# First attention: scores of two units on alternating row groups, exponential read from PSUM, block copies on GpSimd

## The diff under test

The scores of two units (same tile, neighbouring row groups) are issued together: both masks first, then the 16 matmuls, alternating between the two units and with that between the row groups. Queries are negated (by the rotation tables and the mask), so that VectorE takes the minimum, and ScalarE reads the scores from PSUM and writes exp(min - x), in four pieces of 128 columns with a bias each; the subtraction on VectorE is gone. All four block copies are made by GpSimd, ahead of head 6 instead of two ahead of head 7. ScalarE makes its two fused copies (4 and 5) behind the first two exponentials, and the orders of TensorE, ScalarE and VectorE are changed to match; the copy of the transposed memory query (mem_turned) comes behind the last exponential instead of ahead of it.

```diff
--- before.py
+++ after.py
@@ -33,7 +33,7 @@
 SC = float(1.0 / np.sqrt(L1D))
 NEG = -1.0e30
 RSQRT_BITS = 1597463007.0
-HEADS_BEFORE_KEYS = 7
+HEADS_BEFORE_KEYS = 6
 KEEP_WARM = 9
 WHOLE = 2
 SPLIT_BEFORE = 7
@@ -393,25 +393,28 @@
         turn_heads(1)
         fuse_qk(5)
 
-        def score(u):
-
-            t, r = score_unit(u)
-            rows = slice(32 * r, 32 * r + 32)
-            if u == 0:
+        def score_pair(p):
+
+            t = p // 2
+            if p == 0:
                 e.wait_ge(*at("qt", 1))
                 e.wait_ge(*at("kt", 1))
                 e.wait_ge(*at("maskb"))
                 e.wait_ge(*at("gsl", 1))
-            if u >= 4:
-                e.wait_ge(*at("sub", u - 4))
-            b = bank[u % 4]
-            x.matmul(b, identb[:, :], MB[:, t, :].unsqueeze(1).to_broadcast([128, 4, KEYS]), start=True, stop=False,
-                     skip_group_check=True)
+            if p >= 2:
+                e.wait_ge(*at("exp", 2 * p - 3))
+            units = (2 * p, 2 * p + 1)
+            for u in units:
+                x.matmul(bank[u % 4], identb[:, :], MB[:, t, :].unsqueeze(1).to_broadcast([128, 4, KEYS]), start=True, stop=False,
+                         skip_group_check=True)
             for f in range(4):
-                for q, keys in ((0, KT[rows, f, t, 0:3:2, :]), (64, KT[rows, f, t, 0:2, :])):
-                    p = x.matmul(b[q:q + 64, f * KEYS:(f + 1) * KEYS], QT[rows, f, t * 128 + q:t * 128 + q + 64], keys, start=False,
-                                 stop=f == 3, skip_group_check=True)
-            p.then_inc(*mark("score", u))
+                for q, blocks in ((0, slice(0, 3, 2)), (64, slice(0, 2))):
+                    for u in units:
+                        r = score_unit(u)[1]
+                        rows = slice(32 * r, 32 * r + 32)
+                        o = x.matmul(bank[u % 4][q:q + 64, f * KEYS:(f + 1) * KEYS], QT[rows, f, t * 128 + q:t * 128 + q + 64],
+                                     KT[rows, f, t, blocks, :], start=False, stop=f == 3, skip_group_check=True)
+            o.then_inc(*mark("score", p))
 
         def turn_probs(u):
             e.wait_ge(*at("exp", u))
@@ -439,7 +442,7 @@
 
             e.wait_ge(*at("wn", 4 * t + 3))
             if t == 0:
-                e.wait_ge(*at("sub", 5))
+                e.wait_ge(*at("exp", 5))
             else:
                 e.wait_ge(*at("memt", 0))
                 e.wait_ge(*at("att", 0))
@@ -452,7 +455,7 @@
 
             e.wait_ge(*at("memt", t))
             if t == 0:
-                e.wait_ge(*at("sub", 6 + s))
+                e.wait_ge(*at("exp", 6 + s))
             else:
                 e.wait_ge(*at("mema", 0, s))
             for i in range(4):
@@ -481,16 +484,16 @@
                              start=k == 0, stop=k == 1, skip_group_check=True)
             p.then_inc(*mark("wo", t))
 
-        for u in range(8):
-            if u >= 3:
-                turn_probs(u - 3)
-            score(u)
-            if u < 2:
-                fuse_vo(4 + u)
-            if u >= 3:
-                weigh(u - 3)
-
-        turn_probs(5)
+        score_pair(0)
+        score_pair(1)
+        fuse_vo(4)
+        fuse_vo(5)
+        turn_probs(0)
+        for u in range(1, 6):
+            turn_probs(u)
+            if u in (1, 3):
+                score_pair(u // 2 + 2)
+            weigh(u - 1)
         turn_attended(0)
         turn_probs(6)
         weigh(5)
@@ -797,7 +800,7 @@
         for t in range(NT):
             turn_copy(0, t, small("nw")[:, 0:1])
         e.wait_ge(*at("sm2"))
-        x.copy(MB[:, :, :].rearrange("p t k -> p (t k)"), small("mask")).then_inc(*mark("maskb"))
+        x.activation(MB[:, :, :].rearrange("p t k -> p (t k)"), small("mask"), ACT.Copy, scale=-1.0).then_inc(*mark("maskb"))
         for t in range(NT):
             pa, pv = bank[2 * t], bank[2 * t + 1]
             e.wait_ge(*at("proj", t, 0))
@@ -843,17 +846,13 @@
             e.wait_ge(*at("q2", t))
             x.activation(VK[t][:, :, 16:32], Q2[t][:, 16:32, 0:16], ACT.Copy, scale=gq[:, t:t + 1]).then_inc(*mark("vk", t))
 
-        e.wait_ge(*at("vk", 1))
-        e.wait_ge(*at("vkone"))
-        e.wait_ge(*at("rot", 1))
-        x.copy(VKX[0][0:64, :, :], VK[0][0:64, :, :])
-        x.copy(VKX[0][64:128, :, :], VK[1][64:128, :, :]).then_inc(*mark("vkxA", 0))
-        S.value["vkx", 0] = at("vkxA", 0)
-        fused(4)
-
         def exps(u):
-            e.wait_ge(*at("sub", u))
-            x.activation(P[u % 3][:, :, :], P[u % 3][:, :, :], ACT.Exp).then_inc(*mark("exp", u))
+            e.wait_ge(*at("least", u))
+            if u >= 3:
+                e.wait_ge(*at("tp", u - 3))
+            for i in range(4):
+                p = x.activation(P[u % 3][:, i, :], bank[u % 4][:, i * KEYS:(i + 1) * KEYS], ACT.Exp, bias=mx[:, u, i:i + 1], scale=-1.0)
+            p.then_inc(*mark("exp", u))
 
         def probs_turned(u):
             e.wait_ge(*at("tp", u))
@@ -862,11 +861,12 @@
             x.copy(PTd[u % 2][:, :], bank[4 + u % 2][:, :]).then_inc(*mark("ptd", u))
 
         exps(0)
+        exps(1)
+        fused(4)
         fused(5)
-        for u in range(2, 8):
-            if u >= 3:
-                probs_turned(u - 3)
-            exps(u - 1)
+        for u in range(5):
+            probs_turned(u)
+            exps(u + 2)
 
         def mem_turned(t):
             e.wait_ge(*at("tatt", t, 0))
@@ -910,8 +910,8 @@
                 *mark("cdA", t))
 
         probs_turned(5)
+        exps(7)
         mem_turned(0)
-        exps(7)
         probs_turned(6)
         mem_silu(0, 0)
         probs_turned(7)
@@ -1069,7 +1069,7 @@
         e.wait_ge(*at("sm2"))
         cosv = small("cos").rearrange("p (t d) -> p t d", t=NT)
         sinv = small("sin").rearrange("p (t d) -> p t d", t=NT)
-        for s, f, name in ((0, DH ** -0.5, "qs"), (1, 1.0, "ks")):
+        for s, f, name in ((0, -DH ** -0.5, "qs"), (1, 1.0, "ks")):
             sc = small(name)
             x.scalar_tensor_tensor(out=CT[:, :, s, :], in0=cosv, scalar=f, in1=sc.unsqueeze(1).to_broadcast([128, NT, 16]),
                                    op0=ALU.mult, op1=ALU.mult)
@@ -1163,16 +1163,10 @@
         e.wait_ge(*at("gt"))
         x.scalar_tensor_tensor(out=gq[:, :], in0=gt[:, :], scalar=1.0, in1=small("dk"), op0=ALU.add, op1=ALU.mult).then_inc(*mark("gq"))
 
-        def softmax(u):
-
-            e.wait_ge(*at("score", u))
-            v = bank[u % 4].rearrange("p (i n) -> p i n", i=4)
-            x.tensor_reduce(mx[:, u, :], v, AX_X, ALU.max).then_inc(*mark("dv"))
-            e.wait_ge(*now("dv"))
-            if u >= 3:
-                e.wait_ge(*at("tp", u - 3))
-            x.tensor_tensor(P[u % 3][:, :, :], v, mx[:, u, :].unsqueeze(2).to_broadcast([128, 4, KEYS]), ALU.subtract).then_inc(
-                *mark("sub", u))
+        def least(u):
+
+            e.wait_ge(*at("score", u // 2))
+            x.tensor_reduce(mx[:, u, :], bank[u % 4].rearrange("p (i n) -> p i n", i=4), AX_X, ALU.min).then_inc(*mark("least", u))
 
         def weighed(u):
 
@@ -1186,10 +1180,15 @@
             x.tensor_tensor(av, v[:, :, 0:16], r, ALU.mult)
             x.scalar_tensor_tensor(out=am, in0=v[:, :, 16:32], scalar=small("dq")[:, t:t + 1], in1=r, op0=ALU.mult, op1=ALU.mult).then_inc(*mark("wn", u))
 
-        for u in range(8):
-            softmax(u)
-            if u >= 3:
-                weighed(u - 3)
+        for u in range(6):
+            least(u)
+        weighed(0)
+        weighed(1)
+        least(6)
+        weighed(2)
+        least(7)
+        weighed(3)
+        weighed(4)
 
         def attended(t):
             e.wait_ge(*at("tatt", t, 1))
@@ -1443,11 +1442,14 @@
             if h == HEADS_BEFORE_KEYS:
 
                 e.wait_ge(*at("vk", 1))
+                e.wait_ge(*at("rot", 1))
+                for t in range(NT):
+                    e.wait_ge(*now("bt"))
+                    x.tensor_copy(VKX[t][0:64, :, :], VK[t][0:64, :, :]).then_inc(*mark("bt"))
+                    e.wait_ge(*now("bt"))
+                    x.tensor_copy(VKX[t][64:128, :, :], VK[1 - t][64:128, :, :]).then_inc(*mark("bt"))
+                    S.value["vkx", t] = now("bt")
                 e.wait_ge(*now("bt"))
-                x.tensor_copy(VKX[1][0:64, :, :], VK[1][0:64, :, :]).then_inc(*mark("bt"))
-                e.wait_ge(*now("bt"))
-                x.tensor_copy(VKX[1][64:128, :, :], VK[0][64:128, :, :]).then_inc(*mark("vkx", 1))
-                e.wait_ge(*at("vkx", 1))
             e.wait_ge(*at(f"w_fuse{h // 4}"))
             _, _, _, bv, wo = head_ops(h)
             to = btmp[h % 2] if h else bacc
```

## What the kernel has to compute

```python
q, k = apply_rope(rms_norm(q, q_scale), rms_norm(k, k_scale), S, Dh)
gamma = sigmoid(silu(h @ gg_w1) @ gg_w2)
scores = einsum('bhqd,bhkd->bhqk', q, k) * scale          # masked to 0 <= rel < 64
w = softmax(scores, axis=-1)
q_mem = einsum('bhqk,bhkd->bhqd', w * decay * gamma, k)
attn_out = einsum('bhqk,bhkd->bhqd', w, v) @ w_o
phi = silu(q_mem @ mem_w1)
mem_out = (phi + phi ** 2) @ mem_w2
x = x + attn_out * sigmoid(mem_out)
y = rms_norm(x, norm2_w)
x = x + silu(y @ ffn_w1) * (y @ ffn_w3) @ ffn_w2
```

## Where the time went without the edit

| | |
|---|---|
| time, median of 3 runs | 162.01 us |
| profiled execution | span 159.7 us on the slowest core (157.8 to 159.7 us) |
| TensorE matmul | busy 147.8 us, 93% |
| TensorE weight load | busy 123.3 us, 77% |
| VectorE / ScalarE / GpSimd | 86.5 / 66.6 / 69.8 us |
| chain that ended last | PE 76%, DVE 7%, DMA 5%, ACT 3%, POOL 3% |
| granted TensorE clock | full in every fortieth of this core's span |

### Its profile

The page is one execution under the profiler, slowest core; times in us unless marked ns, Lnnn a source line. Parts: engine busy times, 40 slices in busy tenths (PEclk is TensorE's granted clock), DMA queues, the critical chain, the costliest instruction groups (busy, mean ns, idle before and its releaser), DMA issues.

```text
span 159.7 us, 3066 instructions; the slowest of 8 cores (157.8 to 159.7 us)
## 1 busy us (share of the span) xinstructions
PE 147.8 (93%) x1165; PEld 123.3 (77%) x1165; DVE 86.5 (54%) x249; ACT 66.6 (42%) x189; POOL 69.8 (44%) x96
## 2 busy tenths in 40 slices
PE   7649996999999999999999899799998899999993
PEld 7325675577789899999998797577757699999981
DVE  2515999677873344333346647566534669851201
ACT  3213754955365124231113654756860641333230
POOL 1700889999900004030002115999801049998000
PEclk9999999999999999999999999999999999999999
DMA  4999999999989800000008995620000000000000
GB/s 71 226 297 302 344 331 332 332 339 312 334 271 318 328 16 0 0 0 4 0 0 260 298 313 218 215 85 0 0 2 0 4 0 0 0 4 0 0 0 33
DMA packets 4622, 22.31 MB, mean 140 GB/s; under 512 B 640, under 2 KB 1152, under 8 KB 2944
## 3 DMA queue, kind: packets, MB, share of 16 engines
q1 hardware_dynamic: 4608, 22.13, 43.2%
HBM read 21.99 MB, written 0.13 MB: 139 GB/s over the span
## 4 chain that ended last, share of the span: by engine, by line
PE 76%; DVE 7%; DMA 5%; ACT 3%; POOL 3%; issue 2%; SPq 1%; ACTq 0%; DVEq 0%
PE ps L740 10%; PE ps L525 7%; PE ps L760 7%; PE ps L412 5%; DMA w_qkv<-in_w 5%; PE ps L462 5%; PE ps L470 4%; PE ps L534 3%; PE ps L682 3%; PE ps L434 3%; PE ps L421 3%; PE ps L688 3%; PE ps L661 3%; PE ps L647 3%; PE ps L625 2%
## 5 line engine op out<-in xcount | busy, mean ns | idle before, releaser
L1412 POOL TENSOR_TENSOR rs<-ve,negh 128x1 f32<-128x1 f32 x11 | 6.6, 607 | 53.9 <-DVE ve L1041 27.0
L1005 ACT ACTIVATE SG<-ps 128x176 f32<-128x176 f32 x18 | 5.7, 318 | 16.1 <-PE ps L740 16.0
L760 PE MATMUL ps<-fuse_place,QT 128*128 128x256 f32 (+1 forms) x50 | 12.2, 381 | 0.1
L1399 DVE SCALAR_TENSOR_TENSOR rope_place<-SG,cw,ps 128x176 f32<-128x176 f32 x16 | 6.1, 393 | 10.8 <-ACT SG L1005 10.8
L1457 POOL TENSOR_TENSOR bacc<-bacc,btmp 128x256 f32<-128x256 f32 x15 | 11.3, 753 | 1.3
L525 PEld LDWEIGHTS ps<-HT,mlp_place 128*128 128x128 f32 x96 | 11.0, 192 | 0.1
L525 PE MATMUL ps<-HT,mlp_place 128*128 128x128 f32 x96 | 11.0, 275 | 0.0
L972 ACT ACTIVATE P<-ps,l1m 128x256 f32<-128x256 f32 x16 | 7.4, 470 | 6.6 <-DVE l1m L1331 6.6
L760 PEld LDWEIGHTS ps<-fuse_place,QT 128*128 128x128 f32 (+1 forms) x50 | 9.0, 190 | 1.4 <-ACT QT L1020 0.5
L370 PE MATMUL ps<-w_qkv,HT 128*128 128x512 f32 (+1 forms) x16 | 7.4, 627 | 2.8 <-DMA w_qkv<-in_w 2.8
L412 PE MATMUL ps<-KT,QT 32*64 32x128 f32 x128 | 8.7, 274 | 0.0
(11 more groups left out here) (267 smaller groups left out, 400.0 us busy)
## 6 DMA issues: line engine op xcount, KB each, us to landing
fuse_place<-in_w SPq DMA_DIRECT2D x4, 1158.0 KB, 16.3
mlp_place<-in_w SPq DMA_DIRECT2D x4, 1056.0 KB, 12.0
mlp_place<-in_w SPq DMA_DIRECT2D x3, 768.0 KB, 27.5
mlp_place<-in_w SPq DMA_DIRECT2D x4, 512.0 KB, 23.3
fuse_place<-in_w SPq DMA_DIRECT2D x2, 1024.0 KB, 11.1
fuse_place<-in_w SPq DMA_DIRECT2D x1, 1152.0 KB, 5.6
w_moe<-in_w SPq DMA_DIRECT2D x1, 1056.0 KB, 18.5
fuse_place<-in_w SPq DMA_DIRECT2D x1, 1056.0 KB, 7.2
```

The costliest lines, as they stand in the source:

```text
L760: p = x.matmul(bank[2][:, 0:256], HMT[g % 2][0:n, i * 128:i * 128 + 128], moe_down(c)[0:n, :], start=c == 0, stop=c == MOE_CHUNKS - 1, ski ...
L1412: x.tensor_tensor(rs[:, L, t:t + 1], ve[:, L, t:t + 1], negh[:, :], ALU.pow).then_inc(*mark("rs", L, t))
```

## Measured

Faster: a run takes 2.4% less time than it did.

The changed kernel takes 157.99 us (median of 4 runs, 157.70 to 158.47) beside 162.02 us for the kernel before: ratio 0.9762, 95% interval 0.9732 to 0.9791, so 4.0 us less. The kernels of experiments 2 and 5 ran only with some cores at a lower granted clock (164.7 to 172.9 us and 169.8 to 190.4 us, cause open), so their whole times are not compared and their stage is read on a core whose clock was full throughout it.

What follows compares the result with a forecast made beforehand. The prediction took TensorE to bound the kernel where the change acts: four pairs save 3.4 us, about 2.2 remain after waits for ScalarE, so 162.0 - 2.2 = 159.8 us, range 158.5 to 161.2.

Steps and rivals of the forecast that it cites:

- a saving of 2.2 us: From first scores to first memory matmuls: these start near 45.1 us instead of 47.22, leaving about 2.2 us of 3.4.
- TensorE bounds the stage, without idle time: From the first scores at 28 us to the memory MLP, the chain of waits stays on TensorE, never idle.
- Alternating row groups bring the pace down: Score matmuls on TensorE: a pair takes 1.2 us instead of 2.04, four pairs save 3.4 us.
- the borrowed price: Score matmuls on TensorE were expected to run at the weighing matmuls' pace, 37 ns instead of 64 ns.
- 1.2 us are given back to ScalarE's longer exponential and the late copy of MEMT: ScalarE's four-piece exponential and MEMT copy behind the last one make TensorE wait; about 2.2 us remain of 3.4.
- the exponential of unit 3: TensorE was expected to wait about 0.3 us for this ScalarE exponential, because pairs make the work lumpy.
- the prediction's own stepping: Going through the changed order with the assumed durations put the first memory matmuls near 45.1 us instead of 47.22.
- VectorE loses its subtractions and isn't a limit: VectorE, in the softmax of the scores, loses eight subtractions and gets no limit; no saving in us was given.
- GpSimd's extra copies do no harm: GpSimd takes two more block copies, well ahead of their use; its bias sum ends about 1.2 us later.
- The way to the other side: Row groups don't overlap, scores keep 1.02 us per unit, ScalarE adds about 1 us: 163.0 us; chance of slower 0.08.

Runs made afterwards that it cites:

- experiments 2 and 5: 2: changed kernel, both units of a pair reading one row group, 164.7 to 172.9 us; 5: changed kernel, units one after the other, second mask between, 169.8 to 190.4 us.

## Looking back

### Why the prediction was right in its direction and too small in its size

The main cause of the measured 4.0 us (162.02 to 157.99 us, ratio 0.9762, 0.9732 to 0.9791) is that the score matmuls of two units, on different row groups of the array, run at once. (A unit is 128 queries and four heads; the stage is what lies between the first mask and the first memory matmuls.) Two units take 1.03 us together, where one alone took 1.02; four pairs save 4 x 1.01 = 4.0 us on an engine without idle time. With that overlap taken away (the units one after the other with a mask on the whole array between them, all else as changed) a unit took 1.02 us again and the stage 19.64 us, against 19.35 in the kernel before and 15.25 in the changed one. With the alternation kept but both units on one row group a pair took 1.94 us.

The prediction had a saving of 2.2 us where the stage gave 4.1. Of the missing 1.9 us some 0.6 are the pace of the scores, 1.0 what was to be given back to ScalarE, and 0.35 small terms left out. Point by point:

- **TensorE bounds the stage, without idle time: right.** It was busy for all 19.35 us of the stage before, and a saving there went through to the end: behind the stage the chain is the same within 0.1 us.
- **Alternating row groups bring the pace down: right, but mis-sized.** The prediction took the pace of the weighing matmuls, 37 ns a record, and so 1.2 us for a pair and 3.4 us for all. It was 32 ns, 1.03 us and 4.0 us. The step that failed is the borrowed price: the weighing loads 128 rows and streams 33 columns. The scores' own pace told the right number. At 64 ns with two tiles of the array in use (one row group, two halves of the queries) a tile comes to 2 x 64 = 128 ns for a record; over four tiles that gives 32 ns, which is what was measured. With 64 instead of 128 streamed columns the pace fell to 21 ns, so nothing at 30 or 37 ns holds the records back.
- **1.2 us are given back to ScalarE's longer exponential and the late copy of MEMT: wrong, and the largest miss.** The prediction expected TensorE to wait 0.3 us for the exponential of unit 3 and more at the end. The chain shows no wait for unit 3. Its last stretch before the first memory matmuls, 39.93 to 43.41 us, takes 3.48 us, and the TensorE work in it, by its lengths of before (three weighings and a transpose at 0.59, two at 0.44), is 3.24, so 0.24 us more. Not all of that is ScalarE's: with the exponential as one instruction instead of four, the same stretch took 3.38 us (39.60 to 42.98) without a wait for ScalarE, one of its transposes now being 0.59 long. The whole stage then became 0.18 us shorter, and the time 157.76 us, 0.4 us less by the ratios with overlapping intervals. So ScalarE cost about 0.2 us. One step that failed is adding lengths of instructions: back to back on ScalarE the next one starts before the last has ended, so four pieces and a copy, reckoned at 1.1 + 0.59 = 1.7 us per unit, cost 1.49 us by their starts. That explains only a part. Stepping the changed kernel's order and waits through again (an estimate: masks 0.44 and scores 1.2 us per pair, the other lengths as in the traces, 0.05 us per wait) has the first memory matmuls wait 0.5 us for ScalarE with 1.1 and 0.59, and 0.1 us with 1.01 and 0.48, so the lengths explain 0.4 us. (With the measured 1.03 us per pair the same stepping gives 15.3 us for the stage, measured 15.25.) The other 0.7 of the 1.2 us lie in the prediction's own stepping, which isn't written out, and where it went wrong stays open.
- **Small terms left out: 0.35 us.** Issued in groups, the two fused products take 1.01 us instead of 1.16 and the first two transposes 1.09 instead of 1.18, and the eight masks 1.99 instead of 2.10. The sum is then 4.04 + 0.15 + 0.09 + 0.11 - 0.24 = 4.15 us for the stage, measured 19.35 - 15.25 = 4.10.
- **VectorE loses its subtractions and isn't a limit: right, and worth more than the prediction said.** With the subtraction put back and the row groups still alternating the kernel took 159.92 us (0.9857, 0.9833 to 0.9882): 2.3 us of gain by the ratio instead of about 4, with TensorE idle 1.34 of 17.00 us while the chain ran mostly on VectorE. The exponential from PSUM is worth about 1.5 us once the scores are fast; with slow scores it and all else in the change brought nothing in the stage (19.64 against 19.35 us).
- **GpSimd's extra copies do no harm: borne out** as far as the chain shows. They ended at 32.3 us, ahead of the first weighing at 34.93, and its sum ended at 45.10 us instead of 43.88, the 1.2 us forecast. They were not tried alone.
- **The way to the other side (no overlap, 163 us) did not come about.**

An expectation written after the result also failed. With the two units one after the other the kernel was expected back at 162.0 us; it took 160.44 (0.9896, 0.9842 to 0.9949), and a pair 1.52 us. Half of the saving, 0.52 of 1.01 us per pair, needs no alternation, only that no matmul on the whole array stands between units on different row groups; the finer alternation brings the other 0.49.

### What to carry to other kernels

Small matmuls that leave row groups of the array free gain by being issued next to matmuls on other row groups, alternating if possible, with masks and other matmuls on the whole array moved out from between; here twice as many tiles in use halved the distance between records, from 64 to 32 ns; other factors were not tried. Once that engine is faster, look at who feeds it: here the gain needed a subtraction taken off VectorE, and with half of the streamed columns 1.4 us less work on TensorE made the stage only 0.3 to 1.0 us shorter, with the chain on ScalarE. Price a row of instructions on ScalarE by the distance between starts, not by the sum of lengths.

### What the runs showed of the hardware that was not expected

- A score unit on another row group ran into the one ahead of it by itself: two in a row took 1.52 us, with a matmul on the whole array between them 1.02 us each.
- Worked out from the distances, a tile of 32x64 took 128 ns for a record of 128 columns whether two or four tiles were in use (2 x 64 and 4 x 32 ns), and 84 ns for 64 columns (4 x 21 ns). By the Trainium skill, "TensorEngine Tiling (Array Packing)", section "Key Properties", different tiles can load weights and multiply in parallel; the traces agree, with two units on different row groups in 1.03 us where one took 1.02.
- Four exponentials of 128 columns from PSUM started 0.25 us apart (1.01 us for four) although the profile gives each about 0.44 us, and the copy of 512 columns behind them started before the last ended.
